# Attention's row maxima: two heads in one reduction on short diagonal blocks, and a capped share of maxima per step

### What is the reference?

```python
scores = jnp.einsum('bhtd,bhsd->bhts', q, k) / scale
causal = jnp.tril(jnp.ones((t, t), dtype=bool))
scores = jnp.where(causal, scores, -jnp.inf)
probs = jax.nn.softmax(scores, axis=-1)
attn = jnp.einsum('bhts,bhsd->bhtd', probs, v)
out = attn.transpose(0, 2, 1, 3).reshape(b, t, N_HEADS * D_HEAD)
return out @ Wo + bo
```

### What was edited?

A query tile of 128 rows sees `width` keys, a multiple of 128. Before, each head's row of scores was cut into pieces of 512 columns and a last one of what is left. After, where 128 or 256 columns are left over, two heads of the same partition half share one unit: their pieces lie side by side in the bank, and one reduction with two outputs takes both maxima. Of the 640 units of a batch 128 become 64. In the plan, the share of a step is also capped: at most 1.4 times the step's modelled time times the ratio of all modelled reduction time left to all modelled step time left.

```diff
-FIRST, LIMIT, RATE, CARRY = 8, 96, 1.35, 800
+FIRST, LIMIT, RATE, CARRY, SPREAD = 8, 96, 1.35, 800, 1.4
...
             width = (J * TPC + tt + 1) * P
+            whole = width // CH if width % CH <= CH // 2 else -(-width // CH)
             for pair in range(HPG // 2):
-                for n in range(-(-width // CH)):
+                for n in range(whole):
                     w = min(CH, width - n * CH)
-                    units += [(c, tt, 2 * pair + par, n, n * CH, w, n * CH + w == width) for par in range(2)]
+                    units += [(c, tt, (2 * pair + par,), n, n * CH, w, n * CH + w == width) for par in range(2)]
+            if whole * CH < width:
+                units += [(c, tt, (par, par + 2), whole, whole * CH, width - whole * CH, True) for par in range(2)]
...
     def reduce_time(n):
-        return units[n][5] / 0.96 + 100
+        return len(units[n][2]) * units[n][5] / 0.96 + 100
+
+    def step_time(k):
+        c, j = steps[k]
+        return HPG * (CH - max(0, j - TPC * QCH[c]) * P) / 1.2 + 200
...
     for k, (c, j) in enumerate(steps):
-        w = CH - max(0, j - TPC * QCH[c]) * P
-        share, reduced, a = RATE * HPG * w / 1.2 + 200, over, n
+        left = sum(map(reduce_time, range(n, len(units)))) / sum(map(step_time, range(k, len(steps))))
+        share, reduced, a = min(RATE * (step_time(k) - 200) + 200, SPREAD * left * step_time(k)), over, n
         due = max([done[x] for x in range(len(done)) if starts[x] - (TPC if x > 1 else 2) <= k + 1])
         while n < len(units) and (n < due or (reduced < share and n < done[c] + LIMIT)):
...
                 def maximum(n):
-                    c, tt, h, _n, c0, w, last = units[n]
-                    at, lo = unit_at[n], h % 2 * HALF
+                    c, tt, heads, _n, c0, w, last = units[n]
+                    at, lo = unit_at[n], heads[0] % 2 * HALF
                     if at >= NMX:
                         pe.wait_ge(s_red, at - NMX + 1)
-                    q0 = qcol(c, h // 2) + tt * P
-                    mm = nc.tensor.matmul(mx[at % NMX][:, 0:w], qs[lo:lo + M_ROW, q0:q0 + P],
-                                          ks[lo:lo + M_ROW, kcol(c) + c0:kcol(c) + c0 + w], start=True, stop=not last)
-                    if last:
-                        for half in range(2):
-                            mm = nc.tensor.matmul(mx[at % NMX][:, w - P + half * HALF:w], idb[lo:lo + HALF, half, :],
-                                                  fut[lo:lo + HALF, half, half * HALF:P], start=False, stop=half == 1)
+                    for i, h in enumerate(heads):
+                        q0 = qcol(c, h // 2) + tt * P
+                        mm = nc.tensor.matmul(mx[at % NMX][:, i * w:(i + 1) * w], qs[lo:lo + M_ROW, q0:q0 + P],
+                                              ks[lo:lo + M_ROW, kcol(c) + c0:kcol(c) + c0 + w], start=True, stop=not last)
+                        if last:
+                            for half in range(2):
+                                mm = nc.tensor.matmul(mx[at % NMX][:, (i + 1) * w - P + half * HALF:(i + 1) * w], idb[lo:lo + HALF, half, :],
+                                                      fut[lo:lo + HALF, half, half * HALF:P], start=False, stop=half == 1)
                     mm.then_inc(s_mx, 1)
...
                 def reduce(n):
...
-                    nc.vector.reduce_max(mxp[c % 2][:, piece, col:col + 1], mx[at % NMX][:, 0:w], AX.X).then_inc(s_red, 1)
+                    nc.vector.reduce_max(mxp[c % 2][:, piece, col:col + 2 * len(heads) - 1:2],
+                                         mx[at % NMX][:, 0:len(heads) * w].rearrange("p (h w) -> p h w", w=w), AX.X).then_inc(s_red, 1)
```

More of the change, by code:

```diff
@@ L760, in reduce @@
                 def reduce(n):
-                    c, tt, h, piece, _c0, w, _last = units[n]
+                    c, tt, heads, piece, _c0, w, _last = units[n]
                     at = unit_at[n]
@@ L765, in reduce @@
                         dve.wait_ge(s_mrow, c - 1)
-                    col = tt * HPG + h
-                    nc.vector.reduce_max(mxp[c % 2][:, piece, col:col + 1], mx[at % NMX][:, 0:w], AX.X).then_inc(s_red, 1)
+                    col = tt * HPG + heads[0]
+                    nc.vector.reduce_max(mxp[c % 2][:, piece, col:col + 2 * len(heads) - 1:2],
+                                         mx[at % NMX][:, 0:len(heads) * w].rearrange("p (h w) -> p h w", w=w), AX.X).then_inc(s_red, 1)
                 def rows(c):
```

### What does the profiler show before the change?

How to read it: one execution, slowest core, us unless ns; L and a number is a source line. 1 busy time by engine, 2 the same in 40 slices (tenths; PEclk the granted TensorE clock), 3 DMA queues, 4 the chain that set the end, 5 groups by cost and what they waited for, 6 DMA issues and landing times. The chain is left out here.

```text
span 3337.0 us, 66731 instructions
## 1 busy us (share of the span) xinstructions
PE 2626.1 (79%) x23180; PEld 1286.8 (39%) x23180; DVE 2434.2 (73%) x6080; ACT 1898.6 (57%) x3062; POOL 1502.6 (45%) x1463
## 2 busy tenths in 40 slices
PE   6899997889999777689999876768999977757700
PEld 3222234432223356542223355633222335746600
DVE  6789966478998447678899466767899844776734
ACT  4467774435777636644777744753577763765700
POOL 1234345312232457312555466611445446727866
PEclk9689998768999989977999989976899998989955
DMA  1323343100010329811223137931223242979953
GB/s 63 129 100 133 124 182 139 54 9 37 37 48 34 147 75 312 260 41 20 39 35 43 20 140 253 322 106 33 33 33 43 32 150 84 322 258 268 287 150 118
DMA packets 241551, 393.05 MB, mean 118 GB/s; under 512 B 20928, under 2 KB 207168, under 8 KB 238144
## 3 DMA queue, kind: packets, MB, share of 16 engines
q1 hardware_dynamic: 173056, 262.91, 23.3%
q0 software_dynamic: 68160, 125.88, 15.2%
HBM read 200.49 MB, written 187.70 MB: 116 GB/s over the span
## 5 line engine op out<-in xcount | busy, mean ns | idle before, releaser
L767 DVE TENSOR_REDUCE mxp<-mx 128x1 f32<-128x512 f32 (+3 forms) x2560 | 1389.6, 604 | 188.3 <-PE mx L570 91.0
L672 ACT ACTIVATE pt<-sc 128x1024 f32<-128x1024 f32 (+3 forms) x1280 | 1095.6, 895 | 568.7 <-PE sc L592 561.6
L566 PE MATMUL mx<-ks,qs 48*128 48x512 f16 (+3 forms) x2560 | 826.0, 384 | 90.0 <-DVE mxp L767 59.2
L743 POOL TENSOR_SCALAR_AFFINE_SELECT pt<-pt 128x512 f32<-128x512 f32 x256 | 163.1, 637 | 1107.7 <-ACT pt L672 1107.4
L592 PE MATMUL sc<-qs,ks 50*128 50x512 f16 (+3 forms) x2560 | 614.1, 363 | 53.8 <-ACT pt L672 36.4
L607 PE MATMUL pv<-pt,vs 128*32 128x512 f32 (+3 forms) x5120 | 638.7, 572 | 5.6 <-ACT ot L660 3.1
L566 PEld LDWEIGHTS mx<-ks,qs 48*128 48x128 f16 x2560 | 209.2, 95 | 804.8 <-DVE mxp L767 723.7
L1300 POOL DMA_INDIRECT x_slots<-x_row,slot x288 | 301.0, 1045 | 120.0 <-issue 108.7
L1330 DVE COPY wt<-w_all 128x1024 f16 x512 | 220.2, 440 | 173.7 <-issue 133.9
L728 POOL DMA_INDIRECT acc<-y_slots,slot x192 | 297.2, 1548 | 54.7 <-issue 51.5
L1232 PE MATMUL px<-id,attn 128*128 128x128 f16 x2048 | 144.0, 226 | 200.0 <-DVE xt L1346 109.4
(11 more groups left out here) (168 smaller groups left out, 3495.1 us busy)
## 6 DMA issues: line engine op xcount, KB each, us to landing
attn<-x_slots SPq DMA_DIRECT2D x128, 576.0 KB
y_slots<-ys SPq DMA_DIRECT2D x128, 512.0 KB
x_slots<-empty SPq DMA_DIRECT2D x64, 576.0 KB, 4.9
w_all<-w_dram SPq DMA_DIRECT2D x16, 2304.0 KB, 19.7
w_dram<-w_out POOLq DMA_DIRECT2D x12, 768.0 KB, 3.9
xs<-xt SPq DMA_DIRECT2D x16, 512.0 KB, 4.2
xin<-x SPq DMA_DIRECT2D x16, 512.0 KB, 6.0
acc_dram<-x SPq DMA_DIRECT2D x4, 2048.0 KB, 6.2
```

What stands on the lines that cost most here:

```text
L566: mm = nc.tensor.matmul(mx[at % NMX][:, 0:w], qs[lo:lo + M_ROW, q0:q0 + P], ks[lo:lo + M_ROW, kcol(c) + c0:kcol(c) + c0 + w], start=True, ...
L672: nc.scalar.activation(pt[k % NP][:, 2 * pair:2 * pair + 2, r:CH], sc[at % NSC][:, :, 0:CH - r], ACT.Exp, scale=DH ** -0.5).then_inc(s_ex, 1)
L767: nc.vector.reduce_max(mxp[c % 2][:, piece, col:col + 1], mx[at % NMX][:, 0:w], AX.X).then_inc(s_red, 1)
```

### What were the times without the change?

| what | value |
|---|---|
| median of three runs | 3346.64 us |
| the profiled execution's own time | 3338.78 us |
| its span in the profile | 3337.0 us |
| mean granted TensorE clock | 0.883 of full |
| TensorE busy | 2626.1 us, 79% |
| VectorE busy | 2434.2 us, 73% |
| ScalarE busy | 1898.6 us, 57% |
| VectorE's reductions `mxp<-mx` | 2560, 1389.6 us |
| ScalarE's exponentials `pt<-sc` | 1280, 1095.6 us |
| TensorE's products for maxima `mx<-ks,qs` | 2560, 826.0 us |
| TensorE's mask products `mx<-fut,idb` | 2048, 264.3 us |
| TensorE's scores `sc<-qs,ks` | 2560, 614.1 us |
| TensorE's products with values `pv<-pt,vs` | 5120, 638.7 us |

### What did the forecast say?

It took TensorE to limit both halves of the change, with VectorE also nearly full: of at most 26 us a batch, a little under half, 12 us, was expected, 48 us for four batches, giving 3298 us, range 3268 to 3330.

### Faster or slower?

Change in run time: -1.6%.

The kernel after takes 3292.09 us (3285.24 to 3296.3, four runs) against 3345.76 us for the kernel before (3342.35 to 3347.62, four runs): a ratio of 0.9839, 95% interval 0.9822 to 0.9857, so 54 us less. Its profiled execution took 3296.3 us.

The account below looks back on a forecast made before the run.

Parts of the forecast that it names:

- the first reason: Steady attention: VectorE busy 74.7 and TensorE 74.4 of 80 us; in the tail VectorE does almost nothing for about 32 us.
- The tail: End of each attention: maxima moved into VectorE's idle 32 us, at most 128 us in all if VectorE alone mattered.
- The price of a merge: Attention's short reductions, 512 merged into 256: each merge saves 153 ns and a 38 ns gap, 49 us of VectorE in all.
- TensorE as a ceiling: Attention: TensorE's free time, 22 us a batch before the tail and 4 us in it, allows at most 26 us a batch.
- a guessed share: Attention: a little under half of the 26 us a batch expected, 12 us, with three buffers between two nearly full engines.
- Where the clock is at half, a merge gives nothing: Much of a batch's first 70 us of attention: TensorE at 1.2 GHz, 9.8 of 10 us busy, so merges gain nothing.
- The way to a slower kernel: Attention: VectorE waits for a merged unit's up to six matmuls, tail maxima delay ScalarE's scores; 0.06 for over 0.2% slower.
- its slower case: Attention: an assumed 0.03 us on each of 2304 units, 69 us, less the 48 us gain, ending at about 3368 us.

### Why was the prediction right, and where it was wrong?

Forecast were 3298 us in a range of 3268 to 3330, and 48 us of gain. Measured were 3292.09 us and 54 us. The time was right, and so was the first reason, that two nearly full engines and an idle tail share the gain. The steps that led to the sum were partly wrong, and that the number came out so near was partly luck.

**The main cause** is that VectorE's reductions and TensorE's products for them pace attention together, and that the change takes work off VectorE and moves some of it from steps where it is short of time to steps where it was idle. With each reduction reading only half of its columns, and every matmul unchanged, the launch fell by a further 183 us. With TensorE's mask products left out instead, and VectorE's work unchanged, it fell by 51 us. Each part of the change alone brings 41 us: the merge of two heads' short blocks gave a ratio of 0.9878 (0.9848 to 0.9908), the cap 0.9876 (0.9857 to 0.9895). Together they bring 54 us. That both lessen the same shortage would explain part of this; but in the attentions of the profiles the two give 23 and 28 us, and together 45, so most of the difference between 82 and 54 us stays open.

**The tail.** The prediction said that the maxima end some 32 us ahead of the attention and that VectorE idles there. The stretch from the last reduction to the attention's end was 41.0 us and is now 16 to 18 us. With the cap alone, steps 100 to 139 of 160 went from 104.4 to 90.2 us and the last twenty from 37.9 to 44.4; the whole attention got 6.9 us shorter. That is the mechanism forecast. The last sixty steps, by twenties, had 87, 78 and 0 reductions before and 74, 57 and 33 with the cap alone: the last ones cost more than before, the others less. About 2 us of the gain may be clock: steps 100 to 119 had a granted clock of 0.97 before and 1.00 with the cap, and with the merge alone they took 53.3 us at 0.97 in one attention and 51.1 at 1.00 in another. The tail itself was mis-sized, 41 us where the prediction had 32.

**The price of a merge was mis-sized.** The prediction took the profiled durations, 2 x 286 against 418 ns, and added a gap: 0.19 us a merge. But consecutive reductions overlap in the records. The trace has these median durations, and from start to start of two consecutive reductions these most frequent values:

```
columns      duration   start to start
128          281 ns     198 ns
256          415 ns     331 ns
512          681 ns     598 ns
```

So a merge saves 2 x 198 - 331 = 65 ns of VectorE, 17 us for 256, not 49. The busy time of the reductions fell by about as much with the whole change, from 1389.6 to 1371.7 us. The Trainium skill, page "Perfetto Trace Analysis", section "Optimizing Scalar/DVE Operations", puts VectorE's overhead per instruction on PSUM at about 125 ns and the profiled latency at about twice that, since the acknowledgement of the write overlaps the next instruction. The overlap agrees with this trace; the size doesn't: 598 - 331 is 267 ns for 256 columns, so 331 - 267 = 64 ns is the fixed part of the spacing, and some 150 ns that of the duration. The measurement decides.

And yet a merge is worth more than 65 ns: 41 us for 256 with the merge alone (0.16 us each), 23 us in the attentions of its profile (0.09), and 13.7 us for the 96 of a kernel that merges in the first six chunks only (0.14). Part of the surplus may be clock: steps 20 to 39 took 65.3 us at a granted clock of 0.84 before and 62.7 at 0.89 with the merge, in each of the four attentions. But the clock isn't all of it. In three stretches of 20 steps with a granted clock of 1.00 before and with the merge alone, 25 merges took 3.0 us off 150.7, 0.12 us each. What makes up the remainder is not settled. One merge also takes one hand-over of a bank out of the ring between TensorE and VectorE (TensorE's weight loads for the maxima waited 804.8 us before and 735.8 with the merge alone, mostly for VectorE), but no run measured what a hand-over costs by itself.

**TensorE as a ceiling: wrong.** The prediction read TensorE's 93% busy as 7% free, and said that 26 us an attention is all that could come back. With each reduction reading only half of its columns an attention took 46 us less than in the kernel after, 57 less than in the kernel before, with TensorE's work untouched. For the 1129 matmuls of steps 40 to 99, at a granted clock of 1.00 in both, its busy time shrank from 137.4 us of 148.2 before the change to 128.7 of 133.7 as the waits went; the likely reading is that a matmul's record grows when the engine is held up (the mean record of a product for the maxima was 383 ns after the change and 365 with the halved reductions). The Trainium skill, page "Trainium Kernel Development and Optimization", section "Best Practices", says to judge the distance to the roofline by the use of the arithmetic and by the busy share of weight loads, "not matmul (`TensorMatrix`) busy %". The trace agrees: in those steps before the change the matmuls were busy for 0.93 of the time and the weight loads for 42.35 of 148.2 us, and 14.5 us could still be taken away. TensorE isn't free either: without the mask products, by an estimate 20 us of columns an attention at the full clock, the attention fell by 14 us, and VectorE's idle time before reductions by about as much (249.5 to 195.6 us over four attentions). The forecast of 12 us an attention was a little under half of that ceiling of 26; that it came out near the measured 11.2 was luck, a wrong ceiling times a guessed share.

**"Where the clock is at half, a merge gives nothing": wrong.** With the merge alone, steps 0 to 39 went from 142.9 to 137.1 us, the larger part of its gain in the profile. Of that, steps 0 to 19 took 3.2 us off 77.6 at nearly the same mean granted clock, 0.71 before and 0.70. The next chunk's maxima are forced there in bursts. In the kernel before, steps 10 and 11 of the fourth attention took 19.0 us:

```profile
2319.40:2338.40 19.00, 17.82 (x77) 4.93 (x76) 16.26 (x31) 4.24 (x5) 3.08 (x2) 0.61 0.15 21
```

In the kernel after, the same two steps took 18.0 us:

```profile
2284.80:2302.80 18.00, 16.59 (x85) 4.95 (x84) 16.25 (x30) 4.32 (x5) 3.10 (x3) 0.68 0.15 22
```

With the reductions of the kernel after cut to half the columns they took 11.4 us:

```profile
2135.50:2146.90 11.40, 10.72 (x75) 3.99 (x67) 9.20 (x28) 4.35 (x5) 3.13 (x3) 0.94 0.27 35
```

TensorE's records fill 0.92 to 0.94 of the time in all three and the work is nearly the same. VectorE's cut alone gives back 6.6 of 18.0 us, while the granted clock goes from 0.68 to 0.94. How much of it is the faster hand-over and how much the clock, these rows don't say.

**The way to a slower kernel**, that VectorE waits for the up to six matmuls of a merged unit, is hardly seen. With the merge alone, the 256 merged reductions have 48.1 us of idle time before them, where the 512 small ones had 45.4; with the cap as well it is 70.1. The prediction had put 69 us on such waits in its slower case. The steady steps 40 to 99 are 1.5 us longer an attention than before, at a clock of 0.93 to 1.00 in stretches where it was 1.00. With the cap alone, which has no merged units, they are 148.1 us, at a clock of 1.00.

### What carries over to other kernels?

Read what a change saves on a streaming engine from the distance from start to start of back-to-back instructions, not from their durations; the kernel may gain more than that, as here 0.12 to 0.16 us a merge where VectorE itself saves 0.065. Don't take TensorE's busy share as its load: halve the other engine's work in an experiment and see whether the time moves. Where one engine is short of time in a stage and idles at its end, spread its optional work to the end. Compare the granted clock of two kernels stretch by stretch before a difference of a few us is put down to the change.

### What did the runs show of the hardware?

- A reduction of PSUM columns to two outputs costs as one to one output: 686 against 683 ns for 512 columns, 419 against 418 for 256.
- The granted clock of TensorE fell to 1.2 GHz for 3 to 10 us at a time amid full work behind step 40, at other steps in each kernel. In the kernel with the merge alone, steps 100 to 119 took 51.1 us at a granted 1.00, 53.3 at 0.97 and 56.8 at 0.88, with the same instructions. What set these dips off was not found; in the two profiles of the kernel before, those behind step 40 fell in the same stretches of 20 steps, 100 to 119 and 140 to 159.
